# Another order of turns for the steps of a four-layer graph kernel: layer 3, layer 2 and layer 0's rest begin elsewhere in a turn

## The diff under test

Only three constants of the order differ; every step, its instructions and its waits stay as they were. D begins a turn at its step 5 (`v`) in place of 15 (`top` of the fourth head), C at 24 in place of 18, B at 26 in place of 23, and the 180 letters have another order.

```diff
-FIRST_STEP = {"A": 0, "B": 23, "C": 18, "D": 15}
+FIRST_STEP = {"A": 0, "B": 26, "C": 24, "D": 5}
 UNROLLED = 4
-TURNS = ("ACCDDDDABBADAACBADADCBDDCADCCCDDBADABCDDCCABDDDCCCCDBABCCBCAAADDAADBDADCCBADDDDCDDABCDAACDABBCACCDDA"
-         "ADBDBCACAADCDBAAADAACAADDACBCDDABBBAADCBCDAABAAAADDAAADAACABBDADBDDDCACBDCACCCAC")
+TURNS = ("CAADAACBADBAADACBACACCDCABBDDBACDADCACDAADCCADBDDAACCDAADBAAACBDBCCDADDBBBACACDDCDDBDDBAADCDBCAACDBB"
+         "ABADCDACDABADDCDDADDDDABACDADADABDADBBAADDAACABACDDACAAADCDDCCACCCBCDCBACDBCCDCA")
```

## The program it belongs to

```python
# layer 0: attention over (adj | adj.T | eye), then an MLP, two layer norms
q, k, v = split(x @ Wqkv.T + bqkv)
attn = softmax(where(allowed, einsum(q * scale, k), -inf))
x = _layernorm(x + einsum(attn, v) @ Wo.T + bo, ln1_g, ln1_b)
x = _layernorm(x + relu(x @ W1.T + b1) @ W2.T + b2, ln2_g, ln2_b)
# layer 1: mean of the messages of the neighbours
return relu(x @ W_upd + where(deg > 0, einsum('bij,biu->bju', a, x @ W_msg) / maximum(deg, 1), 0) + bias)
# layer 2: graph attention by edge type, 4 heads
weight += mask_t * (e_src[t][:, None] + e_dst[t][None, :])        # for every type t
out = relu(softmax(where(adj == 0, NEG, leaky_relu(weight))) @ h + bias) + h
out = (out - mean) / sqrt(var + EPS) * ln_gamma + ln_beta          # for every head
# layer 3: attention over adj > 0
return softmax(where(adj > 0, q @ k / sqrt(d), -1e9)) @ v @ Wo + bo
```

## Baseline

| | |
|---|---|
| median of 3 runs | 4342.36 us (4334.10 to 4343.22) |
| the profiled execution's own time | 4343.85 us |
| its span | 4342.1 us |
| mean granted TensorE clock (share of full) | 0.98 |
| PE (TensorE matmul) busy | 4155.1 us, 96% of the span |
| DVE (VectorE) busy | 3410.6 us, 79% |
| ACT (ScalarE) busy | 2802.9 us, 65% |
| POOL (GpSimd) busy | 1025.8 us, 24% |
| chain that ended last, share of PE, DVE, issue | 69%, 14%, 10% |

### Its profile

The page is one execution under the profiler, slowest core; times in us unless marked ns, Lnnn a source line. Parts: engine busy times, 40 slices in busy tenths (PEclk is TensorE's granted clock), DMA queues, the critical chain, the costliest instruction groups (busy, mean ns, idle before and its releaser), DMA issues.

```text
span 4342.1 us, 103198 instructions
## 1 busy us (share of the span) xinstructions
PE 4155.1 (96%) x27658; PEld 3235.6 (75%) x27658; DVE 3410.6 (79%) x13896; ACT 2802.9 (65%) x8326; POOL 1025.8 (24%) x974
## 2 busy tenths in 40 slices
PE   5899999999999999999999999999999999999976
PEld 4677777777777777777777777777777777777754
DVE  2588888888888888888888888888888888878863
ACT  2466766766766666666666666666676676666653
POOL 1222222222222222222222222222222222222210
PEclk7899999999999999999999999999999999999996
DMA  2010110110110110110110110110110110011000
GB/s 82 28 33 21 33 36 22 33 36 21 33 36 21 34 36 21 34 36 22 35 34 21 35 34 21 36 33 22 35 33 22 36 34 27 30 34 33 23 17 7
DMA packets 126374, 132.45 MB, mean 31 GB/s; under 512 B 7744, under 2 KB 124480, under 8 KB 125504
## 3 DMA queue, kind: packets, MB, share of 16 engines
q1 hardware_dynamic: 125632, 124.20, 8.9%
HBM read 107.40 MB, written 16.78 MB: 29 GB/s over the span
## 4 chain that ended last, share of the span: by engine, by line
PE 69%; DVE 14%; issue 10%; ACT 4%; DVEq 1%; POOL 1%; DMA 0%; SPq 0%; ACTq 0%; POOLq 0%
PE bank_B L478 24%; PE bank_A L478 14%; PE bank_D L478 11%; PE bank_C L478 6%; PE bank_D L577 4%; PE bank_A L577 3%; DVE pT_C L796 3%; DVE pr_D L780 2%; PE bank_C L577 1%; PE bank_B L518 1%; ACT pr_D L437 1%; DVE pr_C L845 1%; DVE pr_A L780 1%; PE bank_D L518 1%; DVE st_B L724 1%
## 5 line engine op out<-in xcount | busy, mean ns | idle before, releaser
L437 ACT ACTIVATE pr_A<-pr_A,nmax_A 128x256 f32<-128x256 f32 x1024 | 509.0, 505 | 2.3 <-DVE nmax_A L780 2.3
L437 ACT ACTIVATE pr_D<-pr_D,nmax_D 128x256 f32<-128x256 f32 x1024 | 507.4, 502 | 4.5 <-DVE nmax_D L780 4.5
L478 PE MATMUL bank_B<-hT_B,w_s 128*128 128x256 f32 x2048 | 493.6, 384 | 0.0
L780 DVE CUSTOM_DVE_ANT_0 pr_A<-bank_A,mask_A 128x256 f32<-128x256 f32 x1024 | 381.2, 419 | 142.5 <-PE bank_A L478 142.5
L478 PE MATMUL bank_B<-w_s,ffT 128*128 128x256 f32 x2048 | 490.1, 382 | 0.4 <-DVE ffT L877 0.4
L478 PEld LDWEIGHTS bank_B<-w_s,ffT 128*128 128x128 f32 x2048 | 379.0, 190 | 77.1 <-issue 25.4
L780 DVE CUSTOM_DVE_ANT_0 pr_D<-bank_D,mask_D 128x256 f32<-128x256 f32 x1024 | 379.8, 417 | 69.6 <-PE bank_D L478 36.3
L478 PEld LDWEIGHTS bank_B<-hT_B,w_s 128*128 128x128 f32 x2048 | 371.1, 191 | 62.1 <-issue 21.5
L442 ACT ACTIVATE pT_A<-bank_A 128x512 f32<-128x512 f32 x512 | 297.0, 594 | 184.2 <-PE bank_A L577 177.9
L442 ACT ACTIVATE pT_D<-bank_D 128x512 f32<-128x512 f32 x512 | 302.2, 590 | 91.7 <-PE bank_D L577 91.7
L437 ACT ACTIVATE pr_C<-pr_C,nmax_C 128x256 f32<-128x256 f32 x512 | 255.2, 502 | 154.1 <-DVE nmax_C L845 153.0
(11 more groups left out here) (165 smaller groups left out, 9745.6 us busy)
## 6 DMA issues: line engine op xcount, KB each, us to landing
adji_A<-adj SPq DMA_DIRECT2D x64, 256.0 KB, 2.8
xin_A<-x SPq DMA_DIRECT2D x64, 256.0 KB, 3.0
adji_B<-adj SPq DMA_DIRECT2D x64, 256.0 KB, 3.7
xin_B<-x SPq DMA_DIRECT2D x64, 256.0 KB, 3.7
adji_C<-adj SPq DMA_DIRECT2D x64, 256.0 KB, 3.9
adji_D<-adj SPq DMA_DIRECT2D x64, 256.0 KB, 3.9
out<-xo SPq DMA_DIRECT2D x64, 256.0 KB, 2.2
w_s<-w SPq DMA_DIRECT2D x2, 1024.0 KB, 8.2
```

Source lines behind the costliest of these rows:

```text
L437: nc.scalar.activation(pr[s][:, h % GROUP, t, :], pr[s][:, h % GROUP, t, :], ACT.Exp, scale=-1.0, bias=nmax[s][:, h, t:t + 1], accum_out=r ...
L478: return nc.tensor.matmul(o, lhsT, rhs, start=start, stop=stop, **k)
L780: V.tensor_tensor_reduce(pr[s][:, h % GROUP, t, :], b[h % 2][:, t, :], mask[s][:, t, :], -1.0, HUGE, ALU.add, ALU.min, nmax[s][:, h, t:t + ...
```

## Forecast, written ahead of the run

The prediction took TensorE to bound the kernel. From 4342 us it took off 21 for the nmax_D wait and added 6 for new tight places, about 4328 us, range 4288 to 4378.

## Measured

Change in run time: +2.1%.

| | before | after |
|---|---|---|
| median | 4341.09 us (4334.1 to 4343.22, 4 runs) | 4430.52 us (4427.3 to 4435.15, 4 runs) |
| ratio | | 1.0209, 95% interval 1.0196 to 1.0221 |
| span of the profiled execution | 4342.1 us | 4429.8 us |
| PE busy | 4155.1 us | 4205.2 us |
| VectorE busy, same 13896 instructions | 3410.6 us | 3511.3 us |

The kernel became 2.1% slower, some 89 us. The page of the kernel after: engine, busy us, share of the span, instructions.

A forecast was written before the change was run, and what follows sets the result against it.

The forecast's parts named there:

- TensorE bounds the kernel, and its work per turn stays the same: Full turns: TensorE busy 63.59 us of 64; no instruction added or removed, one pair of score steps stays interleaved.
- The wait of D's second score step for nmax_D, 0.35 us a turn, goes: At D's second score step: enough TensorE work ahead to cover four reductions; 0.35 us by some 60 turns, 21 us less.
- New tight places, 0.1 us a turn, 6 us: VectorE waits for GpSimd at stats_post1 before scale_post1; sum_0 and sum_1 precede normal_1; 0.1 us a turn, 6 us more.
- The strongest way to the other side: VectorE, 10.5 us slack a turn, falls behind, holding TensorE 0.6 us a turn more: 4378 us; slower by over 0.2%: 0.28.
- The loop's share stays: At the loop's passes: 12.5 us of issue waits, seven times from 1000 to 3000 us, stay, as it keeps four turns.
- Opening and closing unchanged, some 10 us either way: Run's start and end, far below full rate: the last graph's stages follow one another in either order; unchanged, some 10 us either way.

## Looking back

### Why the prediction was wrong

The prediction was 4328 us (its terms, 4342 - 21 + 6, make 4327) with a range of 4288 to 4378; the changed kernel took 4430.52 us, 89 us more than before. **The main cause: the new order puts GpSimd's long elementwise operations beside VectorE instructions that they stretch, at places where TensorE waits for VectorE.** With three such pieces of GpSimd work (the addition that makes xbias_D, both operations on hb, the addition to xin_B) moved to the middle of a turn and nothing else changed, the changed order fell to 4300.4 us and the old one to 4303.8 us; with seven GpSimd operations cut to 8 of 256 columns, which leaves part of the computation out, to 4294.9 and 4296.8 us. Either way the 89 us vanish.

- *TensorE bounds the kernel, and its work per turn stays the same.* The bound was right, and so was the work: a turn grew from 64.80 to 66.16 us with the same 432 matmuls. But the list of work is not its duration. In the new order the second score steps of D (layer 3) and A (layer 0) follow each other on TensorE and use different rows of the array. They took 2.00 us together, since A's row maxima (nmax, made on VectorE) came late, and 1.36 us with the three pieces moved, when both steps were ready and overlapped. The prediction counted only the pair that is interleaved by design.
- *The wait of D's second score step for nmax_D, 0.35 us a turn, goes.* It went: in the old order 0.74 us passed from the start of the step ahead (two transposes, 0.27 us without a wait) to that score step, and in the new order no such wait stands there. It was worth 0.46 us a turn, more than the 0.35 us that the waits of TensorE showed, because part of a short wait hides under the modelled end of the matmul ahead. As a gain of about 21 us this step was sound, but the late nmax of A, the point above, took 0.64 us a turn, more than that.
- *New tight places, 0.1 us a turn, 6 us.* **This is the step that failed.** It was sized from the order of the steps with VectorE's durations of the kernel before, as though an instruction took the same time wherever it stands. In the new order the row maxima of layer 2 went from a mean of 422 to 631 ns and mask_A (the making of A's mask) from 879 to 1473 ns, while z_D (the normalising of D's input) went from 879 to 399 ns; VectorE's busy time grew by 100.7 us. One place alone, xbias_D beside layer 2's second row maximum (1.47 us in place of 0.42), cost 63 us: the kernel took 4367.7 us with that one GpSimd addition moved. hb beside mask_A cost 32 us: with hb alone moved it took 4398.6 us. Nor were the places named the ones that paid. Where stats_post1 stands right before scale_post1, TensorE reaches the norm step 1.08 us after the start of the score step ahead of it, against 1.06 us with the GpSimd work moved; where D's attn_out waits for normal_1, it starts 0.44 us after a transpose step, with and without the GpSimd work.
- *The strongest way to the other side: VectorE falls behind and holds TensorE 0.6 us a turn more, 4378 us.* The right engine and the right path, but less than half the size, 1.36 us a turn in the full turns, and with a slack of 10.5 us a turn named as VectorE's reserve. The average slack did not help where a result was wanted at once: z_D and ctxT_A at the turn's end, vp_A early in the next.
- *The loop's share stays.* It did not quite: the turn with the jump was 1.57 us longer than the others before and 2.84 us after, 0.3 us a turn on average. With the GpSimd work cut small the excess was 2.22 us in the changed order and 1.82 in the old one, so about two thirds of that growth was late VectorE work as well.
- *Opening and closing unchanged, some 10 us either way.* Up to the first turn with all four stages at work it was 250.6 us before and 250.3 after, from the last such turn to the end 207.8 and 213.9 us: within what was allowed.

A rival explanation, that the new order lost because the score, exp and transpose steps of layers 0 and 3 meet without D's v, q and k matmuls between, holds in its mechanism and not in its sum. Three places in a row there (A's last score step with layer 2's strips, turn 4 of D, turn 4 of A) take 0.28, 0.35 and 0.24 us longer than before, and they take just as long in the runs in which the two orders are equally fast. It costs 0.87 us a turn that the new order wins back elsewhere.

Why did such overlaps cost the old order so little? It had them too: there z_D took 0.88 us on average in place of 0.41. But cutting GpSimd's work down took 146 us of busy time from VectorE and only 48 us from the kernel, a third. At z_D TensorE had a 1.7 us step of the MLP queued meanwhile: from the start of the step ahead to D's norm step, which takes z_D, it was 0.22 us with GpSimd's work whole and cut. In the new order it was 0.83 us with the work whole and 0.44 with it cut. In the new order 210 us of VectorE's time were 136 us of the kernel's, two thirds, and for the one worst addition 64 us were 63 us.

The instructions that were stretched are those with two SBUF operands (the row maxima of layer 2, mask_A, xb) and the tensor_scalar from SBUF to SBUF (z). The row maxima of A and D, which take one operand from PSUM, took 419 to 421 ns beside a long GpSimd operation and without one: from 300 to 4000 us, 224 of 892 of A's ran beside one in the changed order, and 464 of 924 in the run with three pieces moved.

The Trainium skill, in SBUF — State Buffer, section "Who interferes with whom", says that a VectorE instruction with two SBUF inputs contends with a GpSimd instruction that reads SBUF, and that a two-port mode, which tensor_scalar may enter, contends as well; whoever comes first keeps the shared pair and the other blocks. The traces agree for GpSimd's additions: in the changed order all 63 row maxima that met xbias_D ended some 0.28 us after it. They do not agree for every pair, and there the measurement decides: mask_A beside the first hb operation, in the old order, took 0.87 us and ended 0.34 us before it, and GpSimd's power of 8 columns did not stretch layer 2's operations on o, which have two SBUF operands (277 ns beside it and without it).

### What to carry to other kernels

When an order of steps changes, list first which long GpSimd operations run beside which VectorE instructions with two SBUF operands, and what TensorE has queued at that moment; durations taken from the old order do not hold there. Put GpSimd's bulk work beside VectorE instructions that read PSUM, here the row maxima of the scores: moving three pieces so gave 0.9% in the old order and 2.9% in the new one. If an engine's busy time changes with its instruction count unchanged, look at the mean duration of each group before looking at waits.

### What the runs showed of the hardware

- A VectorE instruction of two SBUF operands that meets one of GpSimd's long additions ends just behind it: the row maximum of layer 2 took 1.46 us on average in place of 0.42 beside xbias_D (1.26 us) and ended 0.28 us after it, and so did those that met xin_B. The tensor_scalar z_C took 1.35 us in place of 0.41 beside xbias_C and ended 0.15 us after it, 64 times of 64.
- What GpSimd does matters: mask_A took 0.69 us alone, 0.87 us beside hb's first operation (1.49 us, one tensor read) and some 1.48 us beside its second (1.27 us, two tensors read).
- Not every long GpSimd instruction does that. The power of 8 columns (hrs, 1.65 us) ran beside 336 of 448 of the 64-column operations on o from 300 to 4000 us of the changed order, which have two SBUF operands; they took 277 ns beside it and 277 ns without it. So it is GpSimd's traffic with SBUF that counts, or so these two kinds suggest, and not the length of its span; this was not tested apart.
- Two score steps of different tiles and rows overlapped without being interleaved by the program: the second's first matmul began 0.27 us after the first's (1289.91 after 1289.64 us), and both were done in 1.33 us, against 2.08 us one after the other (1324.31 to 1326.39 us).
- A short TensorE wait may show only in part in the row of the matmuls: from 1000 to 3000 us the wait for z_D is 7.0 us at the matmuls and 14.1 us at the weight loads, and that for ctxT_A is 2.9 and 22.1 us.
